# The low-rank feed-forward stages with layer norm, router and products in one block

**Profiler page.** The page is one execution under the profiler, slowest core; times in us unless marked ns, Lnnn a source line. Parts: engine busy times, 40 slices in busy tenths (PEclk is TensorE's granted clock), DMA queues, the critical chain, the costliest instruction groups (busy, mean ns, idle before and its releaser), DMA issues. The chain is left out here.

```text
span 3812.1 us, 55628 instructions
## 1 busy us (share of the span) xinstructions
PE 3231.4 (85%) x18220; PEld 1431.3 (38%) x18220; DVE 2548.2 (67%) x3577; ACT 2544.1 (67%) x3503; POOL 721.3 (19%) x395
## 2 busy tenths in 40 slices
PE   3899999799996688888889999788878367999987
PEld 2122222567764211111257766522356341222235
DVE  6788888677777699999967777577799551000022
ACT  5899999455444699999845545555433347999971
POOL 4455555000002200000000000165544010000010
PEclk8999999899998899999989999899989558999995
DMA  3111110000000211111000000000000001111100
GB/s 97 30 18 24 25 21 13 23 0 1 0 0 5 84 25 17 25 17 25 9 23 0 1 0 0 24 1 0 0 0 0 2 22 39 25 25 25 25 11 23
DMA packets 47299, 66.97 MB, mean 18 GB/s; under 512 B 6993, under 2 KB 25297, under 8 KB 46545
## 3 DMA queue, kind: packets, MB, share of 16 engines
q1 hardware_dynamic: 47184, 65.54, 8.2%
HBM read 47.56 MB, written 17.96 MB: 17 GB/s over the span
## 5 line engine op out<-in xcount | busy, mean ns | idle before, releaser
L836 DVE TENSOR_TENSOR b_direct_probs<-b_direct_s_ps,b_distance 128x1024 f32<-128x1024 f32 x512 | 583.4, 1212 | 30.4 <-PE b_direct_s_ps L713 16.7
L779 ACT ACTIVATE b_direct_probs<-b_direct_probs 128x1024 f32<-128x1024 f32 x512 | 534.7, 1057 | 74.1 <-DVE b_direct_probs L836 45.2
L838 DVE SCALAR_TENSOR_TENSOR a_direct_probs<-a_distance,a_slopes,a_direct_s_ps 128x1024 f32<-128x1024 f32 x384 | 470.3, 1277 | 111.4 <-PE a_direct_s_ps L713 111.4
L1353 ACT ACTIVATE m_mix_hidden<-m_mix_up_ps 128x512 f32<-128x512 f32 x512 | 305.7, 597 | 295.3 <-PE m_mix_up_ps L1297 295.3
L786 ACT ACTIVATE c_att_probs<-c_att_s_ps 128x1024 f32<-128x1024 f32 x512 | 482.5, 1029 | 13.7 <-PE c_att_o_ps L728 13.1
L1305 PE MATMUL m_mix_down_ps<-m_w,m_mix_hidden 128*128 128x128 f32 x4096 | 474.8, 276 | 0.0
L1305 PEld LDWEIGHTS m_mix_down_ps<-m_w,m_mix_hidden 128*128 128x128 f32 x4096 | 467.2, 192 | 15.3 <-issue 15.3
L1297 PE MATMUL m_mix_up_ps<-m_mix_ZT,m_w 128*128 128x512 f32 x1024 | 471.6, 619 | 0.0
L779 ACT ACTIVATE a_direct_probs<-a_direct_probs 128x1024 f32<-128x1024 f32 x384 | 400.4, 1057 | 36.2 <-DVE a_direct_probs L838 12.5
L820 DVE COPY c_out_t<-c_att_o_ps 128x512 f32 x32 | 20.6, 686 | 515.1 <-PE c_att_o_ps L728 515.1
L694 POOL TENSOR_TENSOR a_direct_probs<-a_direct_probs,a_XN 128x1024 f32<-128x1024 f32 x128 | 304.4, 2379 | 266.7 <-ACT a_direct_probs L775 266.7
(11 more groups left out here) (330 smaller groups left out, 3982.7 us busy)
## 6 DMA issues: line engine op xcount, KB each, us to landing
qk_parts<-a_qkv_parts SPq DMA_DIRECT2D x16, 384.0 KB, 2.5
a_q_rows<-qk_parts SPq DMA_DIRECT2D x96, 64.0 KB
a_k_rows<-qk_parts SPq DMA_DIRECT2D x96, 64.0 KB
qk_parts<-b_qkv_parts SPq DMA_DIRECT2D x16, 384.0 KB, 2.5
b_q_rows<-qk_parts SPq DMA_DIRECT2D x96, 64.0 KB
b_k_rows<-qk_parts SPq DMA_DIRECT2D x96, 64.0 KB
c_q_rows<-qk_parts SPq DMA_DIRECT2D x96, 64.0 KB
c_k_rows<-qk_parts SPq DMA_DIRECT2D x96, 64.0 KB
```

The lines of the kernel that those rows point to most:

```text
L779: act.activation(out, out, ACT.Exp).then_inc(exped, 1)
L836: ins = dve.tensor_tensor(out, scores_, near, ALU.mult)
L838: ins = dve.scalar_tensor_tensor(out=out, in0=near, scalar=slopes[:, bass.ds(hg * GH + j, 1)], in1=scores_, op0=ALU.mult, op1=ALU.add)
L1353: act.activation(hidden[:, f, :], up_ps[:, f % UP_BANKS, :], ACT.Silu).then_inc(silu_done, 1)
```

**Timings so far.**

| | us |
|---|---|
| time, median of 3 | 3812.92 |
| span of the profiled execution | 3812.1 |
| second low-rank stage, first VectorE instruction | 3708.49 |
| its first turn on TensorE | 3717.31 |
| its small products | 3730.88 to 3743.16 |
| softmax and outer product, until the first turn of it | 3743.20 to 3749.13 |
| turns of the outer product, base and low-rank products | 3749.13 to 3801.40 |
| first low-rank stage, first VectorE instruction | 3000.45 |
| its first router sum on VectorE | 3035.6 |

**Computes.**

```python
def _L1_ffn_ref(x, base_w, base_b, lora_A, lora_B, router_w, router_b):
    B, S, IN, OUT, E, R = (8, 512, 128, 128, 8, 8)
    LORA_ALPHA = 16
    SCALING = LORA_ALPHA / R
    result = jnp.einsum('bsd,od->bso', x, base_w) + base_b
    logits = jnp.einsum('bsd,ed->bse', x, router_w) + router_b
    gating = jax.nn.softmax(logits, axis=-1).astype(jnp.bfloat16)
    mid = jnp.einsum('bsd,dr->bsr', x, lora_A)
    lora_out = jnp.einsum('bsr,erd,bse->bsd', mid, lora_B, gating.astype(jnp.float32))
    return result + lora_out * SCALING
...
x = x + _L1_ffn_ref(_layernorm(x, axis=-1), ...)
x = x + _L1_attn_b_ref(_layernorm(x, axis=-1))
x = x + _L1_ffn_ref(_layernorm(x, axis=-1), ...)
```

**Patch.** Both blocks become one. Layer norm, turns and copies go by fours of tiles; small products and base products of early fours stand between the turns of x; the softmax is made in two halves of 16 tiles; the four base products of a group stand together, and so do the four low-rank products; the output has four banks and not two. Scaling by 2 moves from the low-rank values to the weights `lora_b`, and GpSimd does it and adds the bias to X. ScalarE's list of work mixes squares, copies and exponentials.

```diff
-        layer_norm(nc, f"{tag}_ln", X, XN, XT, ident, beside={"sync": fetch})
+        LN_TILES = 8
+        FOUR = 4
+        Y_BUFS = 4
+        turned_ps = k.ps(f"{tag}_turned_ps", [P, 2, FOUR, P])
+        small_ps = k.ps(f"{tag}_small_ps", [P, 2, HALF, 2 * (LE + LR)])
+        y_ps = k.ps(f"{tag}_y_ps", [P, Y_BUFS, FOUR, D])
...
+        @block.gpsimd
+        def _(pool):
+            pool.wait_ge(weights_in, 1)
+            assert LORA_SCALE == 2
+            pool.tensor_tensor(w["lora_b"], w["lora_b"], w["lora_b"], ALU.add).then_inc(doubled, 1)
+            for s, c in enumerate(cut):
+                pool.wait_ge(normed, s + 1)
+                pool.tensor_tensor(X[:, c, :], X[:, c, :], over_mid(w["base_b"], LN_TILES), ALU.add).then_inc(based, 1)
         @block.tensor
         def _(pe):
-            for t in range(TILES):
-                last = pe.matmul(small_ps[:, t, :], XT[:, t * P:(t + 1) * P], w["lora"][:, D:D + LE + LR],
-                                 start=True, stop=True)
-            last.then_inc(small_done, 1)
-            def turn(s):
-                if s >= 2:
-                    pe.wait_ge(copied, s - 1)
-                for t in range(4):
-                    last = pe.transpose(t_ps[:, s % 2, t, :], outer[:, 4 * s + t, :], ident)
-                last.then_inc(turned, 1)
-            pe.wait_ge(outer_done, 1)
-            turn(0)
-            for s in range(LSTEPS):
-                if s + 1 < LSTEPS:
-                    turn(s + 1)
-                pe.wait_ge(copied, s + 1)
-                if s >= 2:
-                    pe.wait_ge(added, s - 1)
-                for t in range(4):
-                    tile = 4 * s + t
-                    pe.matmul(y_ps[:, s % 2, t, :], XT[:, tile * P:(tile + 1) * P], w["lora"][:, 0:D],
-                              start=True, stop=False)
-                    last = pe.matmul(y_ps[:, s % 2, t, :], outer_t[:, s % 2, t, :], w["lora_b"],
-                                     start=False, stop=True)
+            def turn_x(g):
+                pe.wait_ge(normed, g // 2 + 1)
+                if g >= 2:
+                    pe.wait_ge(xt_out, g - 1)
+                for t in range(FOUR):
+                    last = pe.transpose(turned_ps[:, g % 2, t, :], XN[:, FOUR * g + t, :], ident)
+                last.then_inc(x_turned, 1)
+            def small(g):
+                pe.wait_ge(xt_out, g + 1)
+                for t in range(FOUR * g, FOUR * (g + 1)):
+                    last = pe.matmul(small_ps[:, t // HALF, t % HALF, 0:LE + LR], XT[:, t * P:(t + 1) * P],
+                                     w["lora"][:, D:D + LE + LR], start=True, stop=True)
+                last.then_inc(small_done, 1)
+            def base(g):
+                if g >= Y_BUFS:
+                    pe.wait_ge(added, g - Y_BUFS + 1)
+                for t in range(FOUR):
+                    at = (FOUR * g + t) * P
+                    pe.matmul(y_ps[:, g % Y_BUFS, t, :], XT[:, at:at + P], w["lora"][:, 0:D], start=(t == 0),
+                              stop=False)
+            def turn_outer(g):
+                pe.wait_ge(outer_done, g // PER_HALF + 1)
+                if g >= 2:
+                    pe.wait_ge(ot_out, g - 1)
+                else:
+                    pe.wait_ge(xt_out, FOURS - 1 + g)
+                for t in range(FOUR):
+                    last = pe.transpose(turned_ps[0:LE * LR, g % 2, t, :], outer[:, FOUR * g + t, :], ident)
+                last.then_inc(o_turned, 1)
+            def lora(g):
+                pe.wait_ge(ot_out, g + 1)
+                for t in range(FOUR):
+                    last = pe.matmul(y_ps[:, g % Y_BUFS, t, :], outer_t[:, g % 2, t, :], w["lora_b"],
+                                     start=False, stop=(t == FOUR - 1))
                 last.then_inc(projected, 1)
+            for g in range(FOURS):
+                turn_x(g)
+                if g == 1:
+                    pe.wait_ge(weights_in, 1)
+                if g >= 1:
+                    small(g - 1)
+                if 2 <= g < 2 + Y_BUFS:
+                    base(g - 2)
+            small(FOURS - 1)
+            pe.wait_ge(doubled, 1)
+            turn_outer(0)
+            for g in range(FOURS):
+                if g + 1 < FOURS:
+                    turn_outer(g + 1)
+                lora(g)
+                if g >= 1 and g + 3 < FOURS:
+                    base(g + 3)
         @block.scalar
...
+            spread(0)
+            spread(1)
+            keep_x(0)
+            keep_x(1)
+            spread(2)
+            keep_x(2)
+            keep_x(3)
+            spread(3)
+            keep_x(4)
+            keep_x(5)
+            exponentials(0)
+            keep_x(6)
+            keep_x(7)
+            keep_outer(0)
+            exponentials(1)
+            for g in range(1, FOURS):
+                keep_outer(g)
         @block.vector
...
+            def add(g):
+                c = fours[g]
+                dve.wait_ge(projected, g + 1)
+                dve.wait_ge(based, g // 2 + 1)
+                dve.tensor_tensor(X[:, c, :], X[:, c, :], y_ps[:, g % Y_BUFS, :, :], ALU.add).then_inc(added, 1)
+            mean(0)
+            mean(1)
+            mean(2)
+            normalise_step(0)
+            mean(3)
+            normalise_step(1)
+            normalise_step(2)
+            shift(0)
+            normalise_step(3)
+            weigh(0)
+            shift(1)
+            add(0)
+            weigh(1)
+            for g in range(1, FOURS):
+                add(g)
```

More of the change, by code:

```diff
@@ L1956, in lora_ffn @@
         k = Kit(nc, stack)
+        LN_TILES = 8
+        LN_STEPS = TILES // LN_TILES
+        FOUR = 4
+        FOURS = TILES // FOUR
+        HALF = TILES // 2
+        PER_HALF = FOURS // 2
+        Y_BUFS = 4
         XN = k.sb(f"{tag}_XN", [P, TILES, D])
         XT = k.sb(f"{tag}_XT", [P, TOK])
-        layer_norm(nc, f"{tag}_ln", X, XN, XT, ident, beside={"sync": fetch})
-        small = k.sb(f"{tag}_small", [P, TILES, LE + LR])
+        square = k.sb(f"{tag}_square", [P, LN_TILES, D])
+        neg_mean = k.sb(f"{tag}_neg_mean", [P, TILES])
+        var = k.sb(f"{tag}_var", [P, TILES])
+        std = k.sb(f"{tag}_std", [P, TILES])
+        eps = k.sb(f"{tag}_eps", [P, 1])
+        logits = k.sb(f"{tag}_logits", [P, TILES, LE])
         top = k.sb(f"{tag}_top", [P, TILES])
@@ L1963, in lora_ffn @@
         outer = k.sb(f"{tag}_outer", [P, TILES, LE * LR])
[L1964 to L1967, removed]
+        outer_t = k.sb(f"{tag}_outer_t", [LE * LR, 2, FOUR, P])
+        turned_ps = k.ps(f"{tag}_turned_ps", [P, 2, FOUR, P])
+        small_ps = k.ps(f"{tag}_small_ps", [P, 2, HALF, 2 * (LE + LR)])
+        y_ps = k.ps(f"{tag}_y_ps", [P, Y_BUFS, FOUR, D])
+        step_done = k.sem(f"{tag}_step_done")
+        mean_ready = k.sem(f"{tag}_mean_ready")
+        squared = k.sem(f"{tag}_squared")
+        std_ready = k.sem(f"{tag}_std_ready")
+        normed = k.sem(f"{tag}_normed")
+        doubled = k.sem(f"{tag}_doubled")
+        based = k.sem(f"{tag}_based")
+        weights_in = k.sem(f"{tag}_weights_in")
+        x_turned = k.sem(f"{tag}_x_turned")
+        xt_out = k.sem(f"{tag}_xt_out")
         small_done = k.sem(f"{tag}_small_done")
-        step_done = k.sem(f"{tag}_step_done")
         shifted = k.sem(f"{tag}_shifted")
@@ L1972, in lora_ffn @@
         outer_done = k.sem(f"{tag}_outer_done")
-        turned = k.sem(f"{tag}_turned")
-        copied = k.sem(f"{tag}_copied")
+        o_turned = k.sem(f"{tag}_o_turned")
+        ot_out = k.sem(f"{tag}_ot_out")
         projected = k.sem(f"{tag}_projected")
@@ L1977, in lora_ffn, with _ @@
         block = stack.enter_context(nc.Block())
-        LSTEPS = TILES // 4
+        cut = [slice(LN_TILES * s, LN_TILES * (s + 1)) for s in range(LN_STEPS)]
+        halves = [slice(HALF * h, HALF * (h + 1)) for h in range(2)]
+        fours = [slice(FOUR * g, FOUR * (g + 1)) for g in range(FOURS)]
+        @block.sync
+        def _(sp):
+            fetch(sp)
+            sp.sem_inc(weights_in, 1)
+        @block.gpsimd
[6 more added lines that the diff above has]
+                pool.tensor_tensor(X[:, c, :], X[:, c, :], over_mid(w["base_b"], LN_TILES), ALU.add).then_inc(based, 1)
@@ L2009, in _, with spread @@
         @block.scalar
         def _(act):
[L2011 to L2017, removed]
+            def spread(s):
+                act.wait_ge(mean_ready, s + 1)
+                for t in range(LN_TILES):
+                    n = LN_TILES * s + t
+                    last = act.activation(square[:, t, :], X[:, n, :], ACT.Square, bias=neg_mean[:, n:n + 1],
+                                          accum_out=var[:, n:n + 1])
+                last.then_inc(squared, 1)
+                act.wait_ge(squared, s + 1)
+                act.activation(std[:, cut[s]], var[:, cut[s]], ACT.Sqrt, bias=eps[:, 0:1],
+                               scale=1.0 / D).then_inc(std_ready, 1)
```

(40 more changed lines are left out.)

**Predicted.** TensorE, at half clock, was taken to bound both low-rank stages. Saving 24 us a stage, 48 in all, gives 3765; full clock, 10 to 13 more a stage, 3742. Forecast 3747 us, range 3726 to 3770.

**Outcome.** Change in run time: -2.2%.

The kernel takes 3727.36 us (median of 4 runs, 3722.6 to 3734.45) and took 3813.69 us before (median of 4): ratio 0.9775, 95% interval 0.976 to 0.9789. It is 86 us faster. In the profiled executions the first stage takes 49.8 us and not 93.4, the second 48.6 and not 92.9, each from its first VectorE instruction to its last product.

What follows compares the result with a forecast made beforehand.

Steps and rivals of the forecast that it cites:

- The price of one change: Second stage's products: 0.22 us idle whenever 128-row and 64-row products alternate; grouping by four leaves about 13 of 64, saving some 11 us a stage.
- The sum: New order at half clock: second stage ends at 3776 and not 3801, 24 us a stage, 48 in all, giving 3765 us.
- The clock: Denser product phase brings TensorE to full clock within some microseconds, 10 to 13 us more a stage: 3742; two chances in three.
- The overlap: Base products of four groups (7.4 us) and most small products move into the layer norm; 6 us of softmax go under products.
- What was to eat gains: Layer norm: ScalarE waits for copies between squares, last step about 5 us later; GpSimd's work on X can slow VectorE's normalising.
- The strongest counter-case: Both stages: gap belongs to every product, clock stays low, in-order waits add more idle than overlap saves: 3825 us; slower 0.02.

**Why the prediction was right, and where a term was off.**

The measured time, 3727.36 us, lies in the range of 3726 to 3770, but only 1.4 us above its lower edge and 20 us below the point of 3747. That it lies inside is in part luck: the two stages alone saved 87.9 us in the profiled executions, and the part before them, which the change leaves alone, took 3.6 us more (3004.05 and not 3000.45).

- **Main cause.** A stage multiplies each tile twice: a base product with 128 rows in the contraction and a low-rank product with 64. The prediction said that every change between the two leaves the weight loads idle, that grouping by four would remove most of these gaps, and that the clock would then rise. That is what the time came from: with the products grouped and nothing else changed, the kernel before fell from 3814.8 to 3756.8 us, as in its second stage the clock of the product phase rose from 0.50 to 1.00 some 4 us in and the phase took 22 us and not 52; with the alternation kept but the low-rank operands padded with zeros to 128 rows it fell to 3748.0; in the new pipeline without base products ahead, the alternation put back raised it from 3738.7 to 3795.4. Of the 86 us, some 57 are this.
- **The price of one change** was put at 0.22 us, the idle time of the weight loads. At the same half clock a product takes 0.43 us when the row count stays and 0.72 when it changes, so a change costs 0.29 us, and a product by itself 0.43 and not the 0.46 (twice 0.23) taken from the expert layers. With 51 changes less, the gaps were worth about 51 x 0.29 = 15 us a stage at half clock and not 11. The sum has a small slip too: from 3801.4 to its own end of stage at 3776 it is 25 us and not 24.
- **The clock**, given two chances in three, did rise. This term was mis-sized, and it is the step that missed: 10 to 13 us more a stage were expected, from a rise "within some microseconds" of the product phase behind the softmax, and small products that run at half clock. In the second stage the clock was up at 0.92 from 3690 us on, 9 us before the small products ended, so that they ended 31.3 us after the stage's first VectorE instruction and not 35.5, and all that followed took 17.2 us, from 3699.1 to 3716.3, where 31 less 10 to 13 had been expected. In the first stage the small products ended even earlier, after 28.1 us, but the clock fell back to 0.50 from 3033 to 3042, and what followed took 21.7 us; why it fell there stays open. The cause of the early rise is the base products between the small ones: without them there, the kernel took 3738.7 us and the clock in the layer norm was 0.50. The Trainium skill, "TensorE: Matmul & The Clock Gate", What's actually happening, says that the throttled state is the default and that activity releases it. The traces agree as far as the clock rose after base products in both stages; but turns and small products kept TensorE over 90% busy for 14 us at 0.50.
- **The overlap.** Moving work into the layer norm and under the softmax was expected to save the other 13 of the 24 us a stage at half clock. The new pipeline alone, with alternating products and no base product ahead, is worth 19 us for both stages; base products ahead add 11, the earlier clock included. That is 15 us a stage. The pause of 6 us for the softmax shrank to 0.21 us.
- **What was to eat gains.** The last layer-norm step came later, 27.6 us after the stage's first instruction and not 19.0; 5 us had been expected. Most of it is VectorE's wait of 6.5 us for the first half's small products. It cost little, since TensorE's idle time for it was 0.30 us. GpSimd's additions of the bias did slow VectorE, as feared: beside them one normalising step took 2.71 us and not 2.14, a small operation on the means 1.30 and not 0.17, and the gates of the softmax 1.55 and not 0.29.
- **The strongest counter-case**, a gap that belongs to every product, is ruled out by the padded run, which has no gap.

**What to carry to other kernels.**

On TensorE, look for idle weight-load time where neighbouring products differ in their number of contraction rows: group like with like, or pad the smaller operand with zeros where the padding is free, which here was a little better than grouping (3748.0 and 3756.8 us). Then read the granted clock beside the busy share: a phase can be 100% busy at half clock for 50 us, and small gaps between its instructions are a cause to look for. Full-width products placed among 16-column ones can bring the clock up early; here that, and the work moved ahead, gave 11 us over two stages, and one stage lost the clock again for 10 us.

**What the runs showed of the hardware that was not expected.**

- More work was faster: 64 rows of zeros in each low-rank product took the kernel from 3814.8 to 3748.0 us, where grouping reached 3756.8.
- A TensorE that the profile shows as busy for all of 50 us, with gaps of 0.22 us in its weight loads only, was held at the 1.2 GHz level; with the gaps out it was at 2.4 GHz some 4 us into the same phase.
- Turns and 16-column products, without base products, did not raise the clock in 22 us, of which TensorE was busy for 20.2 (0.50 from 3683 to 3705 us), while in the kernel after, with base products among them, it was at 0.92 from 3690 us on, 13 us behind the first turn. Turns alone ran at 1.00 for 13 us in the attention layer of the kernel before.
- 16-column products without a gap did not hold the clock: in the kernel before it fell from 0.89 (3731 to 3733 us) to 0.50 (3733 to 3743 us) among them, with TensorE busy throughout.
